# Second attention: the first head's outputs copied into y, y not cleared; last normalisation rows and next head's weight sums moved within its first two iterations

### What is the reference?

```python
x = x + attn0(xn) + ffn0(xn)                          # layer 0
xn = layernorm(x)
x = x + attn1(xn) + ffn1(xn)                          # layer 1

def attn1(xn):                                        # 2 sequences x 1024 tokens, 32 heads of 128
    q, k, v = silu(xn @ qkv_w.T)                      # each (2, 32, 1024, 128)
    attn = decayed_causal_linear_attention(q, k, v)   # state 128x128 carried from block to block
    xf = attn * rsqrt(mean(attn ** 2, -1) + 1e-5)     # over all heads
    return sigmoid(xn @ gate_w.T) * (norm_w * xf) @ out_w.T

def ffn1(xn):
    ...
    return layernorm(shared + routed) * gamma + beta
```

### What does the change do?

For the first head (iterations 2 and 3) `add_out` copies the output product into `y` instead of adding it, and `clear_y` is gone. VectorE runs iterations 2 and 3 outside its loop, which now starts at head 2. Of the last four normalisation tiles, tile 1 is moved behind iteration 0's last sum, and tiles 2 and 3 into iteration 1, one behind the first masked scores and one behind the first scaled queries; the count that `clear_y` gave to the semaphore `y_done` is given there. On GpSimd the sums of the query and key weights of head 1 move from the start of iteration 1 to the start of iteration 0.

```diff
             def even(i, h, after=True):
-                if after:
+                if not after:
+                    hw.sums(pool, UA, 1, pool_turns)
+                else:
                     hw.sums(pool, UB, h, pool_turns)
...
             def odd(i, h, before=True, more=True):
-                if more:
+                if before and more:
                     hw.sums(pool, UA, h + 1, pool_turns)
...
-            def add_out(o, b, n):
+            def add_out(o, b, n, first_pair=False):
                 dve.wait_ge(c_done, NOUT * o + n + 1)
                 yt = y[:, b * NTB + n, :]
+                if first_pair:
+                    nc.vector.tensor_copy(yt, bank[C_BANK[n % 2]][:]).then_inc(y_done, 1)
+                    return
                 nc.vector.tensor_tensor(yt, bank[C_BANK[n % 2]][:], yt, ALU.add).then_inc(y_done, 1)
-            def clear_y(b):
-                nc.vector.memset(y[:, b * NTB:(b + 1) * NTB, :], 0.0).then_inc(y_done, 1)
-            def iteration(i, b, h, before=True):
+            def iteration(i, b, h, before=True, first_pair=False):
...
                 mask_scores(a, 0, attend_head)
+                if after_start(i):
+                    dve_tail_rows(dve, NBLK - 1, range(2, 3))
...
                 scaled_queries(i, b, 1, h)
+                if after_start(i):
+                    dve_tail_rows(dve, NBLK - 1, range(3, TPB))
+                    dve.sem_inc(y_done, Y0)
                 sum_up(i, b, UA, C22, k_f[:, half(0)])
-                if after_start(i):
-                    clear_y(0)
                 states(a, 0)
...
                 queries_lo(i, b, 0)
-                if after_start(i):
-                    clear_y(1)
                 states_lo(a, 0)
...
             sum_up(0, 0, UA, C12, q_f[:, half(0)])
-            dve_tail_rows(dve, NBLK - 1, range(1, 2))
             queries_lo(0, 0, 0)
...
             sum_up(0, 0, UB, C12, gate[:, 0, half(0)])
-            dve_tail_rows(dve, NBLK - 1, range(2, TPB))
+            dve_tail_rows(dve, NBLK - 1, range(1, 2))
             dve.wait_ge(spill.done, 16 * (NBLK - 1))
             iteration(1, 1, 0, before=False)
-            dve.wait_ge(y_done, Y0)
-            with dve.Fori(1, HEADS) as h:
+            iteration(2, 0, 1, first_pair=True)
+            iteration(3, 1, 1, first_pair=True)
+            with dve.Fori(2, HEADS) as h:
                 iteration(2 * h, 0, h)
                 iteration(2 * h + 1, 1, h)
```

More of the change, by code:

```diff
@@ L1884, in iteration @@
                     gated_lo(a - 1, 1)
-                    add_out(o, b, 0)
+                    add_out(o, b, 0, first_pair)
                 mask_scores(a, 0, attend_head)
+                if after_start(i):
+                    dve_tail_rows(dve, NBLK - 1, range(2, 3))
                 if before:
-                    add_out(o, b, 1)
+                    add_out(o, b, 1, first_pair)
                 queries_lo(i, b, 1)
                 scaled_queries(i, b, 1, h)
+                if after_start(i):
+                    dve_tail_rows(dve, NBLK - 1, range(3, TPB))
+                    dve.sem_inc(y_done, Y0)
                 sum_up(i, b, UA, C22, k_f[:, half(0)])
-                if after_start(i):
-                    clear_y(0)
                 states(a, 0)
                 if before:
-                    add_out(o, b, 2)
-                    add_out(o, b, 3)
+                    add_out(o, b, 2, first_pair)
+                    add_out(o, b, 3, first_pair)
                 scores_lo(a, 0)
@@ L1901, in iteration @@
                 if before:
-                    add_out(o, b, 4)
-                    add_out(o, b, 5)
+                    add_out(o, b, 4, first_pair)
+                    add_out(o, b, 5, first_pair)
                 mask_scores(a, 1, attend_head)
                 queries_lo(i, b, 0)
-                if after_start(i):
-                    clear_y(1)
                 states_lo(a, 0)
@@ L1915, in iteration @@
                 if before:
-                    add_out(o, b, 7)
+                    add_out(o, b, 7, first_pair)
                 gated(a, ab, 0)
@@ L1920, in iteration @@
                 if before:
-                    add_out(o, b, 6)
+                    add_out(o, b, 6, first_pair)
             dve_tail_moments(dve, NBLK - 1)
```

### What did one profiled run look like?

One profiled execution on the slowest core, in us unless ns is written; L12 is line 12 of the kernel. 1 busy time (PEld: TensorE's weight loads), 2 busy tenths in 40 slices (PEclk: granted clock), 3 DMA queues, 4 the chain that ended last, 5 costly groups with the idle time before them and its releaser, 6 DMA issues.

```text
span 2447.0 us, 49726 instructions
## 1 busy us (share of the span) xinstructions
PE 2359.8 (96%) x15265; PEld 1265.2 (52%) x15564; DVE 1803.5 (74%) x3025; ACT 1446.1 (59%) x2480; POOL 1528.1 (62%) x1309
## 2 busy tenths in 40 slices
PE   6999989999899999999999999999999999999996
PEld 3444444444455555555555555555555555555553
DVE  8677654656777777777777777777777777777776
ACT  6345422223666666666666666666666666666663
POOL 3344335575766777766666666677776666676663
PEclk9999999999999999999999999999999999999997
DMA  8001010001332222222222222222222222222233
GB/s 262 18 24 30 26 26 1 26 17 38 77 66 61 59 66 66 69 63 63 68 59 61 64 63 65 59 59 68 67 65 66 68 60 59 64 64 64 62 85 120
DMA packets 347492, 151.17 MB, mean 62 GB/s; under 512 B 296096, under 2 KB 317600, under 8 KB 346944
## 3 DMA queue, kind: packets, MB, share of 16 engines
q1 hardware_dynamic: 345344, 146.52, 24.4%
q10 hardware_dynamic: 2112, 4.19, 0.5%
HBM read 75.13 MB, written 8.40 MB: 34 GB/s over the span
## 4 chain that ended last, share of the span: by engine, by line
PE 73%; DVE 2%; issue 1%; ACT 0%; DVEq 0%
PE bank L2012 46%; PE bank L2004 26%; DVE y_sum L1870 0%; DVE y_sum L1997 0%; DVE y_sum L1021 0%; DVE y_sum L1873 0%; PE bank L2160 0%; DVE x_sb L1847 0%; DVE x_sb L1024 0%; ACT y_sum L1003 0%; DVE x_sb L1864 0%; DVE x_sb L1834 0%; ACT region L1599 0%; DVE bank L1803 0%; DVE region L1803 0%
## 5 line engine op out<-in xcount | busy, mean ns | idle before, releaser
L1870 DVE TENSOR_TENSOR y_sum<-bank,y_sum 128x512 f32<-128x512 f32 x512 | 344.5, 683 | 96.2 <-PE bank L2004 96.2
L2004 PE MATMUL bank<-ow_hi,x_sb 128*128 128x512 f16 x1024 | 390.2, 382 | 11.6 <-DVE y_sum L1870 7.3
L1508 POOL TENSOR_TENSOR region<-region 128x512 bf16<-128x512 f32 x128 | 166.0, 1297 | 374.0 <-ACT region L1628 374.0
L2012 PE MATMUL bank<-xnT_hi,w_lo 128*128 128x512 f16 x1024 | 388.5, 379 | 6.6
L2012 PE MATMUL bank<-xnT_hi,w_hi 128*128 128x512 f16 x1024 | 388.6, 379 | 3.7 <-DVE region L1803 1.9
L2012 PE MATMUL bank<-xnT_lo,w_hi 128*128 128x512 bf16 x898 | 340.9, 380 | 0.0
L2012 PE MATMUL bank<-xsum_hi,w_lo 128*128 128x512 f16 x768 | 291.6, 380 | 5.0
L2012 PE MATMUL bank<-xsum_hi,w_hi 128*128 128x512 f16 x768 | 291.8, 380 | 2.5 <-ACT region L1599 2.5
L860 POOL TENSOR_TENSOR w_lo<-w_stage,w_hi 128x1792 bf16<-128x1792 f32 x64 | 230.1, 3596 | 78.2 <-ACT w_hi L856 78.1
L2012 PE MATMUL bank<-xsum_lo,w_hi 128*128 128x512 bf16 x673 | 255.6, 380 | 0.0
L1599 ACT ACTIVATE region<-bank 128x512 f32<-128x512 f32 x256 | 152.7, 596 | 163.8 <-PE bank L2012 163.8
(11 more groups left out here) (258 smaller groups left out, 5865.9 us busy)
## 6 DMA issues: line engine op xcount, KB each, us to landing
w_stage<-proj_w_dram SPq DMA_DIRECT2D x128, 256.0 KB, 2.8
ow_stage<-out_w_dram SPq DMA_DIRECT2D x32, 256.5 KB, 2.7
w_stage<-w_dram SPq DMA_DIRECT2D x24, 224.0 KB, 2.6
x_spill<-x_sb SPq DMA_DIRECT2D x4, 1024.0 KB, 4.6
x_sb<-x_dram SPq DMA_DIRECT2D x3, 1024.0 KB, 11.3
region<-gate_q_dram SPq DMA_DIRECT2D x5, 512.0 KB, 10.0
region<-up_q_dram SPq DMA_DIRECT2D x5, 512.0 KB, 9.2
region<-down_q_dram SPq DMA_DIRECT2D x5, 512.0 KB, 4.2
```

The source lines that it names most:

```text
L1508: nc.gpsimd.tensor_tensor(k_lo[:, b, half(n)], k_f[:, half(n)], k_hi[:, b, half(n)], ALU.subtract).then_inc(k_lo_done, 1)
L1870: nc.vector.tensor_tensor(yt, bank[C_BANK[n % 2]][:], yt, ALU.add).then_inc(y_done, 1)
L2004: mm = nc.tensor.matmul(out, w, a, start=start and n == 0, stop=stop and n == len(pairs) - 1)
L2012: mm = nc.tensor.matmul(out[:], w, a, start=n == 0 and not onto, stop=n == len(pairs) - 1, skip_group_check=onto)
```

### What were the times without the change?

| | |
|---|---|
| time, median of 3 | 2442.5 us |
| profiled execution: time, span | 2449.13 us, 2447.0 us |
| mean granted TensorE clock | 0.991 |
| busy share of the span: PE, DVE, ACT, POOL | 96%, 74%, 59%, 62% |
| chain of waits: PE, DVE | 73%, 2% |
| iteration 0: first matmul | 585.25 us |
| iteration 1: first matmul, by the timeline | about 605.5 us |
| iteration 2: first matmul, by the timeline | 640.08 us |
| granted clock in 612 to 614 and 614 to 616 us | 0.56 and 0.59 |
| the last block's spill: issue, median time to landing | 610.96 us, 4.9 us |
| a transpose of the low keys: median time from issue to landing | 2.5 us |

### Did it help?

The kernel needs nearly the same time, 0.23% less.

The changed kernel took 2440.12 us (median of 20 runs, 2439.10 to 2447.71) beside 2448.2 us for the kernel before (median of 20 runs, 2442.19 to 2451.59). The ratio is 0.9977, 95% interval 0.997 to 0.9984: 5.6 us of 2448.2 us gone, by the interval 3.9 to 7.3 us. So the direction is clear of noise. The two medians lie further apart, 8.1 us, because single runs fall into groups: the runs after with a mean granted clock of 0.993 took 2439.1 to 2440.1 us, those with 0.992 took 2442.3 to 2442.4 us and those with 0.989 to 0.991 took 2444.6 to 2447.7 us. The median after lies in the lowest of these groups, while that of before lies 6 us above the lowest runs of its kernel. The means differ by 5.2 us, close to what the ratio says, so the ratio is used here. The profiled execution after took 2444.89 us (span 2443.1 us).

What follows compares the result with a forecast made beforehand. TensorE was taken to bound the second attention, with only the start open to gain: 11 us of waits and clock loss less 4.5 us given back, 6.5 us, giving 2436.0 us, range 2431.5 to 2440.0.

Steps and rivals of the forecast that it cites:

- the base: Whole kernel: 2442.5 us, the median of three runs, from which the forecast gain of 6.5 us was taken off.
- what is given back: Iterations 0 and 1: a new TensorE wait of about 3 us, perhaps with 1.3 us clock loss; 4.5 us in the sum.
- a new wait for the transposes: TensorE's update: wanted near 618 us, last transpose arrives near 621 us, so about 3 us of waiting remains.
- TensorE's four waits at the start: Iterations 0 and 1: 9.7 us idle through VectorE; about 1 us of the first and nearly all the rest go.
- tile 3 drags spill and transposes along: Iteration 1: tile 3 ends near 614 us instead of 610.8, and the spill and four transposes behind it follow.
- tiles 2 and 3 would be mostly hidden: Iteration 1, VectorE: with GpSimd idle an add takes 0.69, not 1.53 us; both tiles cost about 2.6 us, mostly hidden.
- The clock loss behind the new wait: TensorE after the new wait for its update: perhaps 1.3 us lost to a lower granted clock.
- The sum: Start of the kernel: about 11 us at most gained from waits and clock, less 4.5 given back, makes 6.5 us.

### Why the prediction came out as it did

In what follows the stretch is the time from iteration 0's first matmul to iteration 2's first matmul, where all of the change acts: 54.83 us before, 50.64 us after.

Two steps of the prediction failed: the base, 2442.5 us, from which the gain was taken off, and the size of what is given back, forecast at 4.5 us and 7.4 us in the traces. The mechanism, waits that go, a later tile 3 and a new wait for the transposes, was right.

The main cause of the gain: TensorE waits less for VectorE in iterations 0 and 1; its idle time there fell from 9.72 to 5.74 us. The moved tiles and sums end the first two waits, the dropped clearings the last two, and either part is enough. The clearings dropped alone, with tiles and weight sums where they were, gave a ratio of 0.998 (0.9972 to 0.9989); tiles and sums moved alone, with the clearings kept, gave 0.9984 (0.9975 to 0.9993); the whole change gave 0.9977 (0.997 to 0.9984), that is 5.6 us. The three can't be told apart.

The main cause of the gain being no larger: tile 3 ends later, with it the spill, and the transposes that stand behind the spill in the sync engine's order. TensorE then waits 3.61 us for them. With the spill issued behind the transposes and all else as changed, that wait is gone, the stretch is 45.43 us and the ratio 0.9961 (0.9948 to 0.9974); with the clearings put back there, it is 50.95 us and 0.9991 (0.9982 to 1.0). So dropping the clearings is worth 5.5 us of the stretch where the transposes come early, and 0.3 us in the changed kernel, where they come late.

Point by point:

- That TensorE's four waits at the start were VectorE's doing and would go: right. They were 9.72 us together; the first fell from 1.92 to 0.84 us (forecast: by about 1 us), the second from 2.51 to 0.20 us, the third and fourth went. That is 8.7 us. With the clearings kept and the rest moved, the first two were 0.84 and 0.20 us; with the clearings alone dropped, they stayed at 1.92 and 2.51 us and the other two went but for 0.15 us.
- That tile 3 drags spill and transposes along, and a new wait of about 3 us remains: right in mechanism, and shown by moving the spill. It was 3.61 us. Tile 3 ended 3.5 us later after iteration 0's first matmul than before, close to the forecast's 3.2 us. From spill to last transpose the forecast leaves about 4.5 us; it took 5.46 us, since the two transposes just behind the spill held the sync engine for 1.98 and 1.72 us.
- That tiles 2 and 3 would be mostly hidden, with adds of 0.69 us since GpSimd is idle there: nearly. Both adds took 0.69 us, but the sum behind tile 3 came 0.93 us late for TensorE, and another 0.16 us went to a transpose of the values. With the weight sums put back, the add of tile 2 took 1.53 us and TensorE's wait for that sum 1.80 us, so moving the sums is what keeps GpSimd's work from beside tile 2. The Trainium skill, page "SBUF — State Buffer", section "Who interferes with whom", says that a VectorE instruction with two SBUF inputs contends with a GpSimd instruction that reads SBUF; the rows agree, 0.69 us alone and 1.5 to 1.65 us for the same add beside GpSimd operations with 512 elements per partition.
- The clock loss behind the new wait, forecast at 1.3 us: mis-sized. Stretch less idle time is 44.90 us after and 45.11 us before; it is 42.17 us with the clearings alone dropped and 42.45 us with the spill moved, the two stretches that never fell to the lower clock. By these, 2.5 to 2.7 us were lost after and 2.7 to 2.9 us before (forecast: 2.6 us).
- The sum, 11 gained less 4.5 given back, that is 6.5 us (the two parts of the 4.5, a wait of 3 and a clock loss of 1.3 us, make 4.3): in the traces 8.7 us of waits and 2.9 us of clock (11.6 us) less 4.7 us of new waits and 2.7 us of clock (7.4 us), that is 4.2 us. The failed term is what is given back: new waits of 4.7 us instead of 3, of which the 0.93 us behind tile 3 were taken as mostly hidden, and a clock loss of 2.7 us instead of 1.3. The ratio's interval, 3.9 to 7.3 us, holds both sums.

The time itself, 2440.12 us, lies just above the range's upper end of 2440.0 us. The step that failed there is the base. Waits and clock loss were read from an execution that took 2449.13 us, and their sum was taken off 2442.5 us, the median of three runs within 0.4 us of each other. The kernel before took 2442.19 to 2451.59 us over 20 runs, with a median of 2448.2 us, so the three were near the low end. The 4.2 us of the traces off 2442.5 us would have given 2438.3 us, within the range; 6.5 us off 2448.2 us gives 2441.7 us. The range, meant for one gain, had no room for the spread of the level. The lowest runs, 2442.19 us before and 2439.10 us after, lie only 3.1 us apart; why the gain there is smaller was not shown.

What the runs don't settle: which part alone a kernel should keep, since each shortens the same path and the differences between them are within the noise. The clearings were always dropped together with the copies and with iterations 2 and 3 taken out of the loop; weight sums moved alone were not run, nor was the earlier place of the transposes in the kernel before or with the clearings alone dropped. The level of single runs goes with the granted clock, but what puts a run in one group or another stays open.

### What carries over to other kernels?

Two savings on one path don't add up when a third chain ends just behind it: before adding them, find when each operand of the next matmul arrives, DMA included. Work that is moved later takes along whatever waits for it in another engine's queue; here a store that could wait stood ahead of transposes that TensorE needed next, and changing their order took 2.8 us of waits off the stretch, 5.2 us with the clock. A forecast of a few microseconds of 2,400 wants the spread of the base over many runs, or a stretch of the trace in which alone the change can act; a page whose execution took 2449.13 us beside a median of 2442.5 us is a sign of that spread.

### What did the runs show of the hardware?

The same wait cost differently at the clock. Up to the second wait, the kernel before and the one with only the clearings dropped run the same instructions, and both wait 2.51 us there; before, the matmul behind it took 0.61 us and the granted clock over the next 4 us was 0.56 to 0.59 (the lower of 1.2 and 2.4 GHz for most of it), while in the other it took 0.39 us and the full clock stayed. With the tiles put back, the wait of 3.36 us was followed by three matmuls at full clock before it fell, to 0.60 in the microsecond from 616 us and 0.50 in the two behind it (timeline):

```profile
615.48 0.39 PE L2013 MATMUL bank<-xsum_hi,w_hi 128*128 128x512 f16 x1 [3.36 <-ACT region L1601]
...
616.50 0.63 PE L2013 MATMUL bank<-xsum_lo,w_hi 128*128 128x512 bf16 x1
```

After the change the clock fell during the wait of 3.61 us, to 0.83 from 623 to 624 us and 0.50 in the microsecond behind. The Trainium skill, page "TensorE: Matmul & The Clock Gate", section "What's actually happening", says that the window in which the gate's monitor watches the engine is free-running and isn't reset when a kernel starts, and that the point of the change varies for that reason; these rows agree that it varies, and no run here shows why. In all it made 2.9 us between the two stretches, before and with the clearings alone dropped (45.11 and 42.17 us less idle time), more than several of the differences under study.

A clearing takes longer than its row. Each row says 3.47 us, with 0.80 us of idle time put down to "issue" ahead of it; from the end of the operation ahead to the start of the one behind, each took 4.19 us (617.70 to 621.89 us, and 627.04 to 631.23 us). Without the clearing, the operation behind the same sum started at once (617.64 us after the change, where the sum's row ends at 617.72 us). The clearings thus cost VectorE 8.4 us, not the 6.9 us that the rows sum to.
